# A hypergraph block on one core: other orders on the engines, v's rests on VectorE, and the squared incidence as two fp32r products

**Profiler page.** The page is one execution under the profiler, slowest core; times in us unless marked ns, Lnnn a source line. Parts: engine busy times, 40 slices in busy tenths (PEclk is TensorE's granted clock), DMA queues, the critical chain, the costliest instruction groups (busy, mean ns, idle before and its releaser), DMA issues. The chain is left out here.

```text
span 562.9 us, 13325 instructions
## 1 busy us (share of the span) xinstructions
PE 546.0 (97%) x4016; PEld 498.7 (89%) x4016; DVE 460.6 (82%) x987; ACT 390.2 (69%) x612; POOL 493.3 (88%) x434
## 2 busy tenths in 40 slices
PE   8899999999999999999999999999999999999983
PEld 7789999899999999999999999999999999999962
DVE  3978888888888888888888888888888888887865
ACT  4756678677668776667877766877676777676661
POOL 3689999999999999999999999999999999998862
PEclk9999999999999999999999999999999999999997
DMA  8133244233234322333323323423323332232112
GB/s 250 45 77 109 81 114 112 57 101 103 75 112 112 84 84 93 95 91 112 105 63 102 104 75 112 112 69 83 109 88 99 112 92 76 76 94 58 39 37 75
DMA packets 60744, 51.85 MB, mean 92 GB/s; under 512 B 6452, under 2 KB 56376, under 8 KB 60728
## 3 DMA queue, kind: packets, MB, share of 16 engines
q1 hardware_dynamic: 60728, 51.65, 31.8%
HBM read 34.80 MB, written 16.84 MB: 92 GB/s over the span
## 5 line engine op out<-in xcount | busy, mean ns | idle before, releaser
L1012 PE MATMUL ps_v<-w_hi,h_hi 128*128 128x258 f32 x512 | 141.2, 298 | 0.3 <-ACT h_hi L494 0.3
L536 ACT ACTIVATE out_sb<-z_sb,z_shift,z_rstd 128x256 f32<-128x256 f32 x124 | 64.5, 590 | 103.6 <-DVE z_shift L740 103.6
L1012 PE MATMUL ps_v<-w_lo,h_hi 128*128 128x256 f32 x512 | 133.2, 282 | 0.0
L376 POOL TENSOR_TENSOR sq_pair<-h_sq 128x512 f32<-128x512 f32 x64 | 109.6, 1731 | 9.3 <-ACT h_sq L499 8.9
L677 DVE TENSOR_TENSOR h_lo<-h_sb,h_hi 128x1024 fp32r<-128x1024 f32 x64 | 110.4, 1725 | 4.2 <-ACT h_hi L494 1.8
L360 POOL TENSOR_TENSOR v_lo<-v_sb,v_hi 128x512 fp32r<-128x512 f32 x61 | 106.8, 1770 | 1.3 <-ACT v_hi L523 1.3
L976 PE MATMUL hid<-u_hi,w_hi 128*128 128x512 f32 x256 | 107.0, 418 | 0.4 <-ACT h_sb L486 0.4
L1012 PE MATMUL ps_v<-w_hi,h_lo 128*128 128x258 f32 x512 | 105.9, 288 | 0.5 <-DVE h_lo L677 0.5
L976 PE MATMUL hid<-u_hi,w_lo 128*128 128x512 f32 x256 | 100.9, 394 | 0.0
L1012 PEld LDWEIGHTS ps_v<-w_hi,h_hi 128*128 128x128 f32 x512 | 97.5, 190 | 0.8 <-ACT h_hi L494 0.5
L1012 PEld LDWEIGHTS ps_v<-w_lo,h_hi 128*128 128x128 f32 x512 | 96.9, 189 | 0.0
(11 more groups left out here) (132 smaller groups left out, 1078.3 us busy)
## 6 DMA issues: line engine op xcount, KB each, us to landing
x_sb<-in_x SPq DMA_DIRECT2D x32, 512.0 KB, 3.6
out<-out_sb SPq DMA_DIRECT2D x31, 512.0 KB, 3.4
adj_sb<-in_adj SPq DMA_DIRECT2D x32, 256.0 KB, 3.7
d_inv_all<-d_inv_rows SPq DMA_DIRECT2D x30, 256.0 KB, 3.6
w_rows<-in_L_gnn_W SPq DMA_DIRECT2D x2, 512.0 KB, 5.2
out<-out_sb SPq DMA_DIRECT2D x2, 256.0 KB, 2.1
d_inv_rows<-d_inv SPq DMA_DIRECT2D x30, 2.0 KB, 3.4
gamma_all<-in_L_gnn_gamma SPq DMA_DIRECT2D x1, 256.0 KB, 8.0
```

The source lines that it names most:

```text
L376: nc.gpsimd.tensor_tensor(sq_pair[:, i], h_sq[:, 2 * i], h_sq[:, 2 * i + 1], ALU.add).then_inc(pair_ready, 1)
L536: nc.scalar.activation(out_sb[:, p, b], z_sb[:, b], ACT.Identity, scale=z_rstd[:, b:b + 1], bias=z_shift[:, b:b + 1]).then_inc(out_ready, 1)
L1012: last = nc.tensor.matmul(ps_v[:, b, 0:n], h[:, hb, nodes_b], w[:, hb, 0:n], start=(piece == 0 and i == 0), stop=(piece == 2 and i == 1))
```

**Old kernel.**

| | before |
|---|---|
| median of 3 runs | 564.96 us (564.11 to 565.2) |
| the profiled execution | 565.05 us, span 562.9 us |
| TensorE matmul busy | 546.0 us (97%) |
| VectorE busy | 460.6 us (82%) |
| ScalarE busy | 390.2 us (69%) |
| GpSimd busy | 493.3 us (88%) |
| DMA | 51.85 MB, mean 92 GB/s |

**Reference program.**

```python
H = (adj != 0).astype(x.dtype)
w = adj.reshape(N, -1)[:, :C]                      # first row of adj
Dn = where(Dn > 0, 1 / Dn, 0) of  einsum('nce,ne->nc', H, w)
Be = where(Be > 0, 1 / Be, 0) of  H.sum(axis=1)
conv(x, W, b) = Dn * (H @ (Be * (H^T @ (x @ W^T)))) + b
h = relu(conv(x, W1, b1))                          # 512 features
h = layer_norm(h, gamma, beta)
y = conv(h, W2, b2) + x                            # 256 features
out = layernorm(x + y)
```

**Change tried.** The squared incidence is made of fp32r operands: B^-1 is split into its fp32r part and the rest, the turned incidence (zeros and ones) is scaled by either, and two products are added for each graph. This scaling goes from GpSimd to ScalarE, eight small activations a group. v's rests go from GpSimd to VectorE. TensorE's order is changed so that the products that are not fp32r stand in two blocks of a group: turned squares and sums, then the squared incidence in fp32r; and u, turned incidence, u. The orders of the other engines follow, the normalisation of a group's rows comes one iteration later, and the banks of PSUM are shared out anew. Semaphores for the prologue and the end are adapted.

```diff
@@ TensorE @@
             def square_incidence(k, off):
...
                 for j in range(G4):
-                    last = nc.tensor.matmul(bank[:, j * P:(j + 1) * P], inc_t[:, p, j], edge_inc[:, p, j],
-                                            start=True, stop=True)
+                    for part in range(2):
+                        last = nc.tensor.matmul(ps_adj[:, j * P:(j + 1) * P], inc_t[:, p, j], edge_inc[:, p, part, j],
+                                                start=(part == 0), stop=(part == 1))
                 last.then_inc(s_done, 1)
...
             def iteration(k, off, first, last):
...
                 if exists(k, off + 2):
                     sums(k, off + 2)
-                hidden(k, off, 0)
-                hidden(k, off, 1)
-                if not last:
-                    square_incidence(k, off + 1)
-                hidden(k, off, 2)
-                hidden(k, off, 3)
+                square_incidence(k, off + 1)
+                for hb in range(HB):
+                    hidden(k, off, hb)
                 mix(k, off - 1, 0)
                 mix(k, off - 1, 1)
-                if not last:
-                    make_u(k, off + 1, 0)
+                make_u(k, off + 1, 0)
+                if exists(k, off + 3):
+                    turn_incidence(k, off + 3)
+                make_u(k, off + 1, 1)
                 second(k, off, 0, (0,))
-                if not last:
-                    make_u(k, off + 1, 1)
-                second(k, off, 0, (1,))
                 mix(k, off - 1, 2)
                 mix(k, off - 1, 3)
-                if exists(k, off + 3):
-                    turn_incidence(k, off + 3)
-                second(k, off, 0, (2,))
+                second(k, off, 0, (1, 2))
                 second(k, off, 1)
                 second(k, off, 2)
+                second(k, off, 3)
                 turn_squares(k, off)
-                second(k, off, 3)
@@ VectorE @@
             def inverses(k, off):
...
                 wait(dve, inv_ready, g + 1)
+                nc.vector.tensor_copy(inv_parts[:, 0], inv[:, 0:G4]).then_inc(inv_hi_ready, 1)
...
+                wait(dve, inv_hi_ready, g + 1)
+                nc.vector.tensor_tensor(inv_parts[:, 1], inv[:, 0:G4], inv_parts[:, 0].bitcast(F32), ALU.subtract
+                                        ).then_inc(inv_parts_ready, 1)
...
             def iteration(k, off, first, last):
...
-                h_variance(k, off - 1, (0, 1))
+                sum_squares(k, off - 1)
+                h_means(k, off - 1, (0, 1))
+                h_variances(k, off - 1, (0, 1))
+                if exists(k, off + 3):
+                    incidence(k, off + 3)
+                scale_at(k, off + 1)
+                v_rows(k, off - 1, 0)
                 if exists(k, off + 2):
                     inverses(k, off + 2)
-                if exists(k, off + 3):
-                    incidence(k, off + 3)
-                v_rows(k, off - 1, 0)
                 v_rows(k, off - 1, 1)
-                if not last:
-                    scale_at(k, off + 1)
+                low_v(k, off - 1, 0)
                 h_low(k, off, 0)
                 z_rows(k, off - 1, 0)
+                low_v(k, off - 1, 1)
+                h_low(k, off, 1)
                 z_moments(k, off - 1, 0)
-                h_low(k, off, 1)
                 z_rows(k, off - 1, 1)
+                u_low(k, off + 1, 0)
                 z_moments(k, off - 1, 1)
                 z_variances(k, off - 1, 0)
                 z_variances(k, off - 1, 1)
-                if not last:
-                    u_low(k, off + 1, 0)
-                    u_low(k, off + 1, 1)
-                sum_squares(k, off)
+                u_low(k, off + 1, 1)
                 z_shifts(k, off - 1)
@@ GpSimd @@
             def iteration(k, off, first, last):
...
                 h_scale(k, off - 1, (0, 1))
                 if exists(k, off + 3):
                     edge_columns(k, off + 3)
-                if exists(k, off + 2):
-                    weigh_edges(k, off + 2)
                 residual(k, off, 0)
-                low_v(k, off - 1, 0)
-                low_v(k, off - 1, 1)
                 residual(k, off, 1)
@@ ScalarE @@
+            def weigh_edges(k, off):
...
+                for part in range(2):
+                    for j in range(G4):
+                        last = nc.scalar.activation(edge_inc[:, p, part, j], inc_t[:, p, j].bitcast(F32), ACT.Copy,
+                                                    scale=inv_parts[:, part, j:j + 1].bitcast(F32))
+                last.then_inc(edge_inc_ready, 1)
...
             def iteration(k, off, first, last):
...
+                if not (isinstance(k, int) and grp(k, off) < 2):
+                    normalise(k, off - 2)
                 h_block(k, off, 0)
                 h_block(k, off, 1)
                 v_high(k, off - 1, 0)
                 h_high(k, off, 0)
+                h_block(k, off, 2)
                 v_high(k, off - 1, 1)
-                h_block(k, off, 2)
                 h_block(k, off, 3)
                 h_high(k, off, 1)
                 square(k, off, 0)
                 square(k, off, 1)
+                u_high(k, off + 1, 0)
                 if exists(k, off + 3):
                     copy_inc_t_bf(k, off + 3)
-                for db in range(DB):
-                    u_high(k, off + 1, db)
-                if exists(k, off + 3):
                     copy_inc_t(k, off + 3)
-                if not last:
-                    at_high(k, off + 1)
-                normalise(k, off - 1)
+                u_high(k, off + 1, 1)
+                if exists(k, off + 2):
+                    weigh_edges(k, off + 2)
+                at_high(k, off + 1)
```

More of the change, by code:

```diff
@@ L76, in hypergraph_block @@
         inc_bf = sb("inc_bf", [P, G4, P], BF16)
-        inc_t = sb("inc_t", [P, 2, G4, P])
+        inc_t = sb("inc_t", [P, 2, G4, P], F32R)
         inc_t_bf = sb("inc_t_bf", [P, G4, P], BF16)
@@ L82, in hypergraph_block @@
         inv = sb("inv", [P, 2 * G4])
+        inv_parts = sb("inv_parts", [P, 2, G4], F32R)
         d_inv = sb("d_inv", [P, 2, G4])
         d_inv_all = sb("d_inv_all", [P, 2, P * G4])
-        edge_inc = sb("edge_inc", [P, 2, G4, P])
+        edge_inc = sb("edge_inc", [P, 2, 2, G4, P], F32R)
         at_sb = sb("at_sb", [P, 2, G4, P])
@@ L178, in hypergraph_block @@
         inv_ready = sem("inv_ready")
+        inv_hi_ready = sem("inv_hi_ready")
+        inv_parts_ready = sem("inv_parts_ready")
         d_inv_ready = sem("d_inv_ready")
@@ L236, in over_groups, with turned_inc, sums_bank, turned_squares @@
                     iteration(k, off, False, k == PAIRS - 1 and off == 1)
-        def adj_bank(k, off):
+        def turned_inc(k, off):
             return ps_y if isinstance(k, int) and grp(k, off) == 1 else ps_adj
-        def turned_bank(k, off):
-            return ps_y if isinstance(k, int) and grp(k, off) == 0 else ps_adj
+        def sums_bank(k, off):
+            return ps_adj if isinstance(k, int) and grp(k, off) == 0 else ps_y
+        def turned_squares(k, off):
+            if isinstance(k, int) and grp(k, off) == GROUPS - 1:
+                return ps_adj[:, :].rearrange("p (j i) -> p j i", i=P)
+            return ps_v[:, :, 512 - P:512]
         def u_bank(k, off, db):
@@ L353, in low_at @@
                                         ).then_inc(at_lo_ready, 1)
[L355 to L361, removed]
             def weigh_edges(k, off):
                 g, p = grp(k, off), off % 2
-                wait(pool, inv_ready, g + 1)
+                wait(pool, inv_parts_ready, g + 1)
                 wait(pool, inc_t_ready, g + 1)
                 wait(pool, s_done, g - 1)
-                nc.gpsimd.tensor_tensor(edge_inc[:, p], inc_t[:, p],
-                                        inv[:, 0:G4].unsqueeze(2).broadcast_to([P, G4, P]), ALU.mult
-                                        ).then_inc(edge_inc_ready, 1)
+                for part in range(2):
+                    last = nc.gpsimd.tensor_tensor(
+                        edge_inc[:, p, part], inc_t[:, p].bitcast(F32),
+                        inv_parts[:, part].bitcast(F32).unsqueeze(2).broadcast_to([P, G4, P]), ALU.mult)
+                last.then_inc(edge_inc_ready, 1)
             def add_pair(k, off, i):
@@ L468, in iteration @@
                 z_scale(k, off - 1, (0, 1))
-                if not last:
-                    low_at(k, off + 1)
+                low_at(k, off + 1)
             over_groups(pool, iteration)
@@ L529, in u_high @@
                 nc.scalar.activation(u_hi[:, db], u_bank(k, off, db), ACT.Copy).then_inc(u_hi_ready, 1)
+            def weigh_edges(k, off):
+                g, p = grp(k, off), off % 2
+                wait(act, inv_parts_ready, g + 1)
+                wait(act, inc_t_ready, g + 1)
+                wait(act, s_done, g - 1)
+                for part in range(2):
+                    for j in range(G4):
```

(93 more changed lines are left out.)

25 lines of the change are left out of this document (12 added, 13 removed).

**Effect.** The edit cost 2.2% of the run time.

The changed kernel takes 576.36 us (median of 4 runs, 576.21 to 578.8) beside 564.54 us (563.54 to 565.2) for the kernel before: 1.0221 times as long, with a 95% interval of 1.0189 to 1.0253. It is slower by 12 us; 551 us had been forecast.

A forecast was written before the change was run, and what follows sets the result against it. TensorE was taken to bound the kernel, busy 68.97 of 69 us where the change acts. From 565 us, 17 us saved on TensorE and 3 us given back to waits made 551 us, range 540 to 571 us.

The forecast's parts named there:

- 0.57 us a group saved on TensorE: TensorE, per group: fewer returns to fp32r, a cheaper square and less waiting for turned squares; 17 us over 30 groups.
- 0.1 us given back to waits for VectorE: Second product on TensorE: waits for h_lo, which stands behind v's rests on VectorE; 0.1 us per group, 3 us.
- VectorE's work (16 of 16.1 us): VectorE, per group: rises from about 14.1 to 16 us of 16.1, less some time regained from GpSimd.
- v's rest, counted at half of h's (0.86 us): VectorE: each of v's rests is half an h_lo, 1725 / 2 = 0.86 us, twice per group.
- four saved returns to fp32r: TensorE: six returns become two at 0.08 us each, 0.32 us per group, one of them belonging to the square itself.
- the square would save 0.15 us: TensorE, squared incidence: eight fp32 passes take 0.81 us; fp32r products 0.48, or near 0.10 each; 0.15 us per group saved.
- The rate of float32 columns: Square on TensorE: 128-column fp32r products at fp32 rate, eight taking 1.6 us, giving 577 us; chance of slower overall 0.20.
- the turned squares would wait 0.1 us less: TensorE: the turned squares stand later in the order, with perhaps 0.1 us less waiting per group.

**Why the prediction was wrong.**

The forecast was 551 us, by 0.57 us a group saved on TensorE and 0.1 us given back to waits for VectorE; the kernel takes 576.36 us. Both terms failed: 0.21 us were saved and 0.59 us given back. A group takes 17.04 us where it took 16.66 (the mean of 27 groups).

**The main cause of the 12 us: TensorE waits 0.6 us in every group for v's rest, which VectorE delivers late because GpSimd's residual additions hold it up.** (v's rest is v less its part rounded to fp32r; the mix, y = A v, needs it for its third product.) In the changed order VectorE works out the inverse of the sums, with a cast of 4 elements a partition, ahead of the rest. That cast takes 0.98 us and ends when GpSimd's additions end. The rest is then done 0.45 us after TensorE wants it, and by the starts of its products TensorE loses 0.61 us. With GpSimd's additions left out (the output then lacks x) and every order kept, the cast took 0.17 us, the wait went, and a group took 16.45 instead of 17.04 us (559.1 us in all). With the additions kept and the first rest put ahead of the inverse, a group took 16.70 us and the kernel 567.57 us. The kernel before, with the additions left out, took 16.49 us a group. Against its 16.66 us with them, the balance of a group is: 0.59 us added by this wait, 0.17 us saved because the added squares no longer come late to TensorE, and 0.04 us saved by the new order itself; together 0.38 us more, over 27 groups 10.3 of the 11.7 us of the spans. Another 2.5 us arise ahead of these groups, where TensorE waits, among other things, 0.9 us for the scaled factors of a square, and 1.1 us are saved at the end; neither was tried by itself.

**That VectorE would give back only 0.1 us a group** was the step that turned the sign. The prediction added up VectorE's work (16 of 16.1 us) and looked for the wait in the second product, at h's rest. VectorE was not full: 58.6 of 69 us busy, since h's rest itself fell from 1.73 to 1.24 us with less GpSimd work beside it. By the same token v's rest, counted at half of h's (0.86 us), took 0.68. What counted was the chain from the turned squares of h (they give the variance by which v is scaled) to v's rest, and the moment at which its end is due. In the kernel before, the first rest ended 8.33 us after the start of the turned squares and was due after 8.96: 0.63 us to spare. In the changed kernel it ends after 7.89 us and is due after 7.44. It is due sooner because the squares are now turned after the fourth part of the second product instead of before it, 12 products or 1.4 us later with respect to the next group's mix. The chain could have met the new moment, since without the additions it takes 6.97 us; the 0.81 us by which the cast is held up made it late. Turning the squares earlier again was not tried, so what that would give is not shown. The move of the rests to VectorE alone does not explain it: with the rests put back on GpSimd the kernel took 579.2 us. GpSimd needed 1.31 us for the first of them, which ended 7.81 us after the turned squares began, beside 7.89 on VectorE, and TensorE's third product of the mix still came 0.35 us after the second, where 0.12 is usual.

**That four saved returns to fp32r are worth 0.08 us each** was wrong. (A return is the first fp32r product behind products of another kind.) The 0.08 us after a block of other kinds are there, but as much appears when float32 gives way to bfloat16 inside a block: the turned incidence starts 0.89 us after u's first product, where an fp32r product starts after 0.81. The block of u, turned incidence and u takes 2.07 us, and the same work in three places between fp32r products takes 2.07 us; with GpSimd's additions left out, and so no other wait in the way, a group took 16.45 us with the block and 16.44 without. The block of turned squares, sums and square takes 1.61 us by starts, and its three parts apart in the kernel before 1.63; no run took that block apart in the changed kernel.

**That the square would save 0.15 us** was wrong too. Eight fp32r products of 128 columns take 0.93 us, 0.116 each, about the step of a product with twice the columns (0.12), and not the 0.06 that scaling with columns gave. With its return, the fp32r square costs 0.975 us, and put back to float32 in the same place 0.975 us. The rate of float32 columns, which the prediction feared at 0.20 us each (577 us), did not show either; that the time came out near 577 us is chance.

**That the turned squares would wait 0.1 us less** held: it was 0.17 us, shown by the kernel before without the additions (16.49 us a group). By starts the turned squares came 0.43 us after the pair of products ahead of them before the change, and 0.25 us after it now.

**What to carry to other kernels.**

On a kernel bound by one engine, a re-ordering is costed by the chains that feed that engine, link by link with the moment at which each is due, and not by the sums of the other engines. When work is taken from GpSimd or given to it, look at which VectorE instructions will run beside it: small ones with two operands in SBUF, or a cast, can last as long as the GpSimd instruction that they meet. Before regrouping products to save a cost at their borders, take the whole stretch from first start to the next regular start in both arrangements; a border cost seen at one end may reappear inside.

**What the runs showed of the hardware.**

A VectorE instruction on 128x4 elements takes 0.15 to 0.17 us alone and up to 1.26 us beside GpSimd, ending with GpSimd's instruction. It is not a matter of one operation: with the square in float32 and the cast so left out, the product d_inv behind it took 0.98 us, and the product z_shift took 1.26 us beside GpSimd's rest at_lo. In a run in which the additions met the large rests on VectorE (both operands in SBUF), these grew from 0.68 to 1.41 us and from 1.22 to 2.30 us. Instructions with one large operand in PSUM did not grow: two rows of v took 0.88 us while the additions ran, and 0.88 us with the additions left out. The additions lengthened there as well (two of them 3.00 us instead of 2.55).

The Trainium skill, "SBUF — State Buffer", section "Who interferes with whom", states that the port pair which VectorE and GpSimd share is an exclusive lock; that a VectorE instruction with two SBUF inputs contends with a GpSimd instruction that reads SBUF; that copies and casts can take the pair too, when their operands allow a two-port mode; and that in such a mode whoever issues first has the pair for the whole instruction while the other blocks fully. The cast's 0.98 us, ending 0.03 us from the end of the addition, agrees, and so do v's rows with one SBUF input, which kept their 0.88 us.

In two profiled executions TensorE's granted clock was 0.66 from 10 to 20 us, a mean of its two levels of 1.2 and 2.4 GHz; they reached the first copy of the edge weights at 42.4 and 42.5 us, others with the same prologue and a full clock there at 39.0 to 39.8 us. TensorE had been busy for 7.0 and 7.2 of the first 10 us, and for 7.0 as well in the changed kernel's profile, where the clock stayed at 1.00. What decides it stays open.
